# A fused attention and soft-mixture block: the inverse roots of q and k move from GpSimd to VectorE, and pointwise steps move between engines

### What does this kernel compute?

```python
def attn(x, Wq, Wk, Wv, gq, gk, Wo, bo, ln_w, ln_b):        # x: (16, 512, 256), 16 heads of 16
    x_norm = (x - mean(x)) / sqrt(var(x) + 1e-5) * ln_w + ln_b
    q = l2norm(split_heads(x_norm @ Wq))                     # t / max(sqrt(sum(t * t)), 1e-12), per head
    k = l2norm(split_heads(x_norm @ Wk))
    v = split_heads(x @ Wv)
    resonance = sigmoid((q @ k.T - 0.29514) * 15.0)          # per head, 512 x 512
    modulation = resonance * (q @ gq)[..., :, None] * (k @ gk)[..., None, :]
    return merge_heads(modulation @ v) @ Wo + bo

def ffn(x, gamma, beta, mu, scale, w1, b1, w2, b2):          # 16 experts of 16 slots, hidden 64
    xn = layernorm(x) * gamma + beta
    logits = (l2norm(xn) * scale) @ l2norm(mu, axis=0)       # (512, 256) for each of the 16 batches
    dispatch = softmax(logits, over the tokens)
    combine = softmax(logits, over the 256 slots)
    slot_in = dispatch.T @ xn
    return combine @ (gelu(slot_in @ w1 + b1) @ w2 + b2)

x1 = layernorm(x + attn(x))
out = layernorm(x1 + ffn(x1))
```

### What was edited?

The 128x32 power of `rn` leaves GpSimd. VectorE computes the same inverse roots in eight dependent 128x32 steps (a guess from the bits of the float, one quadratic and one cubic correction), laid between its other steps of the slot. The gated values, and the low parts of z and xn, go from VectorE to GpSimd; VectorE now waits for the low part of the chunk before ahead of writing z or xn again. The bias bo is no longer added by GpSimd to the residual input; a 32-row fp16 matmul puts it into the accumulation of the output projection. The sums of values come a slot earlier relative to their chunk. The dispatch weights are normalised half at j = 3 and half at j = 0, earlier in VectorE's list, and the split of the combine weights goes from the end of j = 0 to the middle of j = 1.

```diff
+GUESS_BITS = float(0x5F1FFFF9)
+STEP_SQUARE, STEP_ONE = -0.703952253, 0.703952253 * 2.38924456
+CUBIC_SCALE = 0.375 ** 0.5
+CUBIC_LINEAR, CUBIC_ONE = -1.25 / CUBIC_SCALE, 1.875
...
-                    sp.wait_ge(z_split, per_slot(i, 2 * c + 2, 2))
+                    sp.wait_ge(z_split, per_slot(i, c + 1))
...
+                def gate_values(i, c):
+
+                    b, j = c // TC, c % TC
+                    pool.wait_ge(gatek_ready, per_slot(i, c + 1))
+                    pool.wait_ge(v_shifted, per_slot(i, c + 1))
+                    if b >= 2 and j == 0:
+
+                        pool.wait_ge(pv_done, per_slot(i, 4 * TC * (b - 1), 4))
+                    nc.gpsimd.tensor_tensor(vpad[:, b % 2, j, :, :].rearrange("p a (o d) -> p a o d", d=HD)[:, :, 0:3:2, :],
+                                            v_raw[:, c % 4, 0:D].rearrange("p (a o d) -> p a o d", o=2, d=HD),
+                                            over(gate_k[:, c % 2, :].rearrange("p (a o) -> p a o", o=2), HD), ALU.mult)\
+                        .then_inc(v_gated, 1)
+
+                def split_z(i, c):
+                    pool.wait_ge(z_hi, per_slot(i, c + 1))
+                    nc.gpsimd.tensor_tensor(z_parts[:, c % 2, 1, :], z[:], z_parts[:, c % 2, 0, :], ALU.subtract).then_inc(z_split, 1)
+
+                def split_xn(i, c):
+                    b, j = c // TC, c % TC
+                    pool.wait_ge(xn_hi, per_slot(i, c + 1))
+                    nc.gpsimd.tensor_tensor(xn_parts[:, b % 2, j, 1, :], xn[:], xn_parts[:, b % 2, j, 0, :], ALU.subtract)\
+                        .then_inc(xn_split, 1)
...
+                    if chunk_ok(s + 4):
+                        gate_values(i, s + 4)
+                        if s % TC:
+                            add_values(i, s + 4)
                     if chunk_ok(s + 5):
                         key_gates(i, s + 5)
-                    c = s + 6
-                    if chunk_ok(c):
-
-                        pool.wait_ge(sums_clamped, per_slot(i, c + 1))
-                        if c >= 2:
-                            pool.wait_ge(qn_ready, per_slot(i, c - 1))
-                        power(rn[:, c % 2, :], sums[:, c % 2, :], 2 * H).then_inc(rn_ready, 1)
-                    c = s - 4
-                    if chunk_ok(c):
-
-                        if c == 0:
-                            pool.wait_ge(weight_loaded, 16 * WEIGHTS)
-                        pool.wait_ge(xr_loaded[c % 2], times(i, 16 * (c // 2 + 1), 16 * LOOP_SLOTS // 2))
-                        nc.gpsimd.tensor_tensor(xr[:, c % 2, :], xr[:, c % 2, :], bo_all[:], ALU.add)\
-                            .then_inc(xb_ready, 1)
+                    if chunk_ok(s + 8):
+                        split_z(i, s + 8)
                     c = s - 5
                     if chunk_ok(c):
+                        split_xn(i, c)
                         pool.wait_ge(xss_clamped, per_slot(i, c + 1))
                         if c >= 2:
 
                             pool.wait_ge(log_step, per_slot(i, c - 1))
                         power(xrn[:, c % 2:c % 2 + 1], xss[:, c % 2, 1:2], 1).then_inc(xrn_ready, 1)
 
-                    if chunk_ok(s + 3) and s % TC != 1:
-                        add_values(i, s + 3)
...
+                    nc.tensor.matmul(wo_bank(c), first_two[:], bo_parts[:], start=True, stop=False)
                     for k in range(KC):
                         last = nc.tensor.matmul(wo_bank(c), coll[:, b % 2, k, j * P:(j + 1) * P], wo[:, k, :],
-                                                start=(k == 0), stop=(k == KC - 1))
+                                                start=False, stop=(k == KC - 1))
                     last.then_inc(wo_ready, 1)
...
+                def split_bo():
+
+                    nc.vector.tensor_scalar(bo_hi, bo_all[0:32, :], W_SCALE, None, ALU.mult).then_inc(bo_step, 1)
+                    nc.vector.tensor_scalar(first_two[:], over(ident[0:32, 0], P), ident[0:32, 1:2], 1.0 / W_SCALE, ALU.add, ALU.mult)\
+                        .then_inc(bo_step, 1)
+                    dve.wait_ge(bo_step, 1)
+                    nc.vector.scalar_tensor_tensor(out=bo_low, in0=bo_all[0:32, :], scalar=W_SCALE, in1=bo_hi,
+                                                   op0=ALU.mult, op1=ALU.subtract).then_inc(bo_step, 1)
+                    dve.wait_ge(bo_step, 3)
+                    nc.vector.tensor_scalar(bo_low, bo_low, ident[0:32, 1:2], None, ALU.mult).then_inc(bo_step, 1)
+                    dve.wait_ge(bo_step, 4)
+                    nc.vector.scalar_tensor_tensor(out=bo_parts[:], in0=bo_hi, scalar=ident[0:32, 0:1], in1=bo_low,
+                                                   op0=ALU.mult, op1=ALU.add).then_inc(bo_step, 1)
...
                 def normalise(i, c):
                     dve.wait_ge(rstd_ready, per_slot(i, c + 1))
+                    if c >= 1:
+                        dve.wait_ge(z_split, per_slot(i, c))
...
-                    nc.vector.tensor_copy(z_parts[:, c % 2, 0, :], z[:]).then_inc(z_split, 1)
-                    dve.wait_ge(z_split, per_slot(i, 2 * c + 1, 2))
-                    nc.vector.tensor_tensor(z_parts[:, c % 2, 1, :], z[:], z_parts[:, c % 2, 0, :], ALU.subtract).then_inc(z_split, 1)
+                    nc.vector.tensor_copy(z_parts[:, c % 2, 0, :], z[:]).then_inc(z_hi, 1)
...
+                def inverse_root(i, c, step):
+
+                    n, r = sums[:, c % 2, :], rn[:, c % 2, :]
+                    if step == 0:
+                        dve.wait_ge(sums_clamped, per_slot(i, c + 1))
+                        if c >= 2:
+                            dve.wait_ge(gatek_ready, per_slot(i, c - 1))
+                        nc.vector.tensor_scalar(r.bitcast(I32), n.bitcast(I32), -0.5, GUESS_BITS, ALU.mult, ALU.add).then_inc(root_step, 1)
+                        return
+                    dve.wait_ge(root_step, per_slot(i, 7 * c + step, 7))
+                    if step == 1:
+                        nc.vector.scalar_tensor_tensor(out=root[:], in0=r, scalar=STEP_SQUARE, in1=r, op0=ALU.mult, op1=ALU.mult)\
+                            .then_inc(root_step, 1)
+                    if step in (2, 5):
+                        nc.vector.tensor_tensor(root[:], root[:], n, ALU.mult).then_inc(root_step, 1)
+                    if step == 3:
+                        nc.vector.scalar_tensor_tensor(out=r, in0=root[:], scalar=STEP_ONE, in1=r, op0=ALU.add, op1=ALU.mult)\
+                            .then_inc(root_step, 1)
+                    if step == 4:
+                        nc.vector.scalar_tensor_tensor(out=root[:], in0=r, scalar=CUBIC_SCALE, in1=r, op0=ALU.mult, op1=ALU.mult)\
+                            .then_inc(root_step, 1)
+                    if step == 6:
+                        nc.vector.scalar_tensor_tensor(out=root[:], in0=root[:], scalar=CUBIC_LINEAR, in1=root[:],
+                                                       op0=ALU.add, op1=ALU.mult).then_inc(root_step, 1)
+                    if step == 7:
+                        nc.vector.scalar_tensor_tensor(out=r, in0=root[:], scalar=CUBIC_ONE, in1=r, op0=ALU.add, op1=ALU.mult)\
+                            .then_inc(rn_ready, 1)
...
-                def gate_values(i, c):
...
-                        dve.wait_ge(xb_ready, per_slot(i, c + 1))
+                        dve.wait_ge(xr_loaded[c % 2], times(i, 16 * (c // 2 + 1), 16 * LOOP_SLOTS // 2))
...
-                def split_combine(i, b):
-
+                def split_combine(i, b, part):
+
+                    if part == 1:
+                        dve.wait_ge(comb_split, per_batch(i, 2 * b + 1, 2))
+                        nc.vector.scalar_tensor_tensor(out=comb_parts[:, :, 1, :], in0=logit[:, b % 2, :, :], scalar=W_SCALE,
+                                                       in1=comb_parts[:, :, 0, :], op0=ALU.mult, op1=ALU.subtract).then_inc(comb_split, 1)
+                        return
                     dve.wait_ge(row_exp, per_batch(i, TC * (b + 1), TC))
                     if b >= 1:
                         dve.wait_ge(comb_turned, per_batch(i, 16 * b, 16))
                     nc.vector.tensor_scalar(comb_parts[:, :, 0, :], logit[:, b % 2, :, :], W_SCALE, None, ALU.mult).then_inc(comb_split, 1)
-                    dve.wait_ge(comb_split, per_batch(i, 2 * b + 1, 2))
-                    nc.vector.scalar_tensor_tensor(out=comb_parts[:, :, 1, :], in0=logit[:, b % 2, :, :], scalar=W_SCALE,
-                                                   in1=comb_parts[:, :, 0, :], op0=ALU.mult, op1=ALU.subtract).then_inc(comb_split, 1)
...
-                def normalise_dispatch(i, b):
+                def invert_sums(i, b):
...
+                def normalise_dispatch(i, b, k):
+
+                    if k == 0:
+                        dve.wait_ge(esum_ready, per_batch(i, 2 * b + 2, 2))
+                        if b >= 1:
+                            dve.wait_ge(disp_turned, per_batch(i, 16 * b, 16))
```

(83 more changed lines are left out.)

### What did one profiled run look like?

One profiled execution on the slowest core, in us unless ns is written; L12 is line 12 of the kernel. 1 busy time (PEld: TensorE's weight loads), 2 busy tenths in 40 slices (PEclk: granted clock), 3 DMA queues, 4 the chain that ended last, 5 costly groups with the idle time before them and its releaser, 6 DMA issues.

```text
span 1030.0 us, 20586 instructions
## 1 busy us (share of the span) xinstructions
PE 873.4 (85%) x6004; PEld 355.4 (35%) x6004; DVE 790.8 (77%) x2361; ACT 685.2 (67%) x1012; POOL 782.6 (76%) x1243
## 2 busy tenths in 40 slices
PE   4479988898998979897989798989989897987875
PEld 2222223233433333242324232324333333354543
DVE  6676677888888877887888778888888882758855
ACT  0258867768586767675777667676868795833563
POOL 3998888888888878887888788888888852435444
PEclk9679999999899989898999899998999998998988
DMA  4354444365665655553546564646555656486992
GB/s 111 74 103 83 96 94 96 73 127 118 127 121 107 135 98 133 108 123 80 119 112 127 113 131 101 129 104 128 119 109 128 124 133 134 96 234 190 290 348 103
DMA packets 328027, 130.82 MB, mean 127 GB/s; under 512 B 280033, under 2 KB 323841, under 8 KB 327937
## 3 DMA queue, kind: packets, MB, share of 16 engines
q1 hardware_dynamic: 317152, 120.23, 52.6%
q10 hardware_dynamic: 10784, 9.58, 3.0%
HBM read 37.49 MB, written 25.17 MB: 61 GB/s over the span
## 4 chain that ended last, share of the span: by engine, by line
POOL 42%; issue 26%; DVE 13%; PE 10%; ACT 4%; SPq 2%; DMA 2%; POOLq 1%; DVEq 0%; ACTq 0%
POOL rn L513 16%; POOL xr L598 4%; POOL rstd L513 3%; POOL yrstd L513 3%; ACT res L683 2%; POOL value_acc L571 2%; POOL xrn L513 2%; PE f L1016 2%; PE coll_ps L882 1%; PE score L1117 1%; DMA xnT<-xn_parts 1%; POOL r L513 1%; PE f L908 1%; POOL yvar L519 1%; POOL v L527 1%
## 5 line engine op out<-in xcount | busy, mean ns | idle before, releaser
L683 ACT ACTIVATE res<-score 128x1024 f32<-128x1024 f32 x512 | 489.3, 1027 | 133.0 <-PE score L865 131.9
L513 POOL TENSOR_TENSOR rn<-sums,minus_half 128x32 f32<-128x32 f32 x64 | 362.1, 5658 | 6.3 <-DVE sums L1284 6.2
L882 PE MATMUL coll_ps<-res,vpad 128*32 128x512 f32 x2048 | 274.6, 609 | 0.0
L865 PE MATMUL score<-stack 64*128 64x512 f16 x1024 | 174.6, 393 | 37.6 <-ACT res L683 35.2
L865 PEld LDWEIGHTS score<-stack 64*128 64x128 f16 x1024 | 40.0, 94 | 218.4 <-ACT res L683 158.9
L908 PE MATMUL f<-wqk_hi,zT 128*128 128x512 f16 x256 | 91.9, 401 | 1.2 <-ACT gate_q L754 0.5
L908 PE MATMUL f<-wv_hi,zT 128*128 128x272 f16 x256 | 65.1, 316 | 20.7 <-DVE v_raw L1264 14.6
L519 POOL TENSOR_TENSOR yvar<-ymv,ln_eps 128x1 f32<-128x1 f32 x64 | 14.7, 230 | 85.3 <-DVE ymv L1354 85.3
L513 POOL TENSOR_TENSOR xrn<-xss,minus_half 128x1 f32<-128x1 f32 x64 | 42.1, 657 | 45.6 <-DVE xss L1383 45.6
L882 PEld LDWEIGHTS coll_ps<-res,vpad 128*32 128x32 f32 x2048 | 43.8, 109 | 78.9 <-issue 63.0
L971 PE MATMUL b<-wo,coll 128*128 128x256 f32 x248 | 69.9, 404 | 0.0
(11 more groups left out here) (188 smaller groups left out, 1793.9 us busy)
## 6 DMA issues: line engine op xcount, KB each, us to landing
xs<-in_L_attn_x_dram SPq DMA_DIRECT2D x64, 128.0 KB, 3.0
xr<-in_L_attn_x_dram SPq DMA_DIRECT2D x64, 128.0 KB, 2.3
x_scratch<-x SPq DMA_DIRECT2D x64, 128.0 KB, 2.1
combine_scratch<-combT SPq DMA_DIRECT2D x16, 512.0 KB, 3.5
out_dram<-res ACTq DMA_DIRECT2D x16, 512.0 KB, 5.4
stack<-x_scratch SPq DMA_DIRECT2D x8, 512.0 KB, 6.2
stack<-combine_scratch SPq DMA_DIRECT2D x8, 512.0 KB, 6.9
res<-x_scratch SPq DMA_DIRECT2D x8, 512.0 KB, 5.8
```

Of the source, the lines that this page charges most:

```text
L513: return nc.gpsimd.tensor_tensor(dst, src, minus_half[:, 0:n], ALU.pow)
L683: nc.scalar.activation(res[:, u, 2 * t:2 * t + 2, :], score_ps[t][:, :, :], ACT.Tanh, bias=-THRESH * SHARP / 2, scale=SHARP / 2).then_inc( ...
L865: last = nc.tensor.matmul(score_ps[t][:, odd, :], stack[rows, b % 2, 1, pair, k * P:(k + 1) * P], stack[rows, b % 2, 0, pair, :], start=Tr ...
L882: last = nc.tensor.matmul(coll_ps[32 * q:32 * q + 32, :], vpad[:, b % 2, k, pair, HD * odd:HD * odd + 2 * HD], res[:, 2 * (w // 2) + q // ...
```

### How fast was the old version?

| what | value |
|---|---|
| median of 3 runs | 1031.36 us (1030.82 to 1032.3) |
| the profiled execution's own time | 1031.85 us |
| its span | 1030.0 us |
| TensorE matmul busy | 873.4 us, 85% |
| VectorE busy | 790.8 us, 77% |
| ScalarE busy | 685.2 us, 67% |
| GpSimd busy | 782.6 us, 76% |
| chain that ended last | GpSimd 42%, issue 26%, VectorE 13%, TensorE 10%, ScalarE 4% |
| largest line in that chain | `rn` on GpSimd, L513, 16% |

### What was predicted before the run?

A GpSimd-VectorE loop was taken to set the 13.6 us slot; afterwards TensorE and VectorE stand close below it. Losing 1.05 us of TensorE idle a slot saves 67 us over 64 slots: 1031 - 67 = 964, rounded to 965 us, range 938 to 997.

### What happened to the run time?

New time over old: 1.0123, so slower.

The changed kernel takes 1044.2 us (median of 4 runs, 1042.18 to 1045.39) against 1031.09 us for the kernel before, measured on the same chip: ratio 1.0123, 95% interval 1.0104 to 1.0143. It is slower, where 965 us had been forecast.

What follows compares the result with a forecast made beforehand.

Steps and rivals of the forecast that it cites:

- a loop through GpSimd and VectorE sets the pace: Steady part: GpSimd (11.4 us a slot) and VectorE (11.3) set the 13.6 us slot; the change takes GpSimd to 7.3.
- VectorE's lump of batch steps: One slot of each batch: VectorE's ymv is up to 5.3 us late, TensorE stands up to 5.9 us for y.
- 11.3 - 1.25 + 1.5, about 11.5 us a slot of VectorE: VectorE's work a slot: loses three 128x256 steps of about 0.42 us, gains eight small ones of 0.19 us each.
- the credit of 1.25 us for moving work to GpSimd: VectorE, each slot: 1.25 us saved by giving three 128x256 steps of about 0.42 us to GpSimd.
- The 0.1 us for the bias matmul: TensorE gains one short matmul a slot, put at 0.1 us, taking it from 12.0 to 12.1 us.
- two thirds of TensorE's idle time goes: Of TensorE's 1.55 us idle a slot, 1.05 us goes; some stays where scores wait for the tanh.
- The prediction's own way to a slower kernel: Eight steps each wait out the one before; VectorE, also awaiting low parts, loops in 13.9 us: 1050 us, slower 0.04.
- The spread filled places where VectorE had waited for rstd: VectorE's lump of batch steps is spread and fills places where it waited for rstd; no separate size given.

### Why was the prediction wrong?

**The main cause of the slowdown: VectorE's steps stand still beside wide GpSimd steps. The prediction put this wait at nothing.** The change gave GpSimd three more 128x256 steps a slot that read memory (the gated values and the low parts of z and xn), 0.67 to 0.89 us each, and put VectorE's eight root steps right beside them. With these three replaced by powers over 3 columns, 1.0 us each on GpSimd, the changed kernel fell from 1044.2 to 1019.8 us, and VectorE's busy time from 12.30 to 10.90 us a slot with the same steps on it. With the three put back on VectorE, it took 1019.5 us. Both come out below the 1031.1 us of the kernel before. So the 25 us that separate a gain of 1.0 to 1.2% from a loss of 1.2% are this interference. Hit were steps with two tensors in memory as inputs (a root step 192 ns alone, 643 beside a wide step; xg 476 and 882) and steps from memory to memory with one input (the cast of z 294 and 547, the first root step 171 and, begun under a wide step, 618), as long as the GpSimd step began first. Root steps that began before the wide one kept their 183 ns. Left alone was what reads PSUM (the scaling of the logits, 473 and 472 ns, 21 of them beside a wide step) and the reduction of the squares (681 and 684, only 6).

The Trainium skill, "SBUF — State Buffer", section "Who interferes with whom", says this: GpSimd's memory ports are VectorE's second pair, a VectorE instruction with two inputs in memory contends with a GpSimd one that reads memory, a cast, a copy or a `tensor_scalar` can too under conditions, and the one that starts second is blocked. The trace agrees in which steps were hit, in which were not, and in the part that the order plays. The page also says that the pair is held for the whole instruction. That isn't borne out for the powers: during GpSimd's 5.6 us powers in the kernel before, 137 two-input VectorE steps of 128x256 ran from start to end, in 416 to 481 ns each, their usual time. The measurement decides: a long power over 32 columns doesn't stand in VectorE's way. What tells a power from a wide step here was not tested.

**The step "a loop through GpSimd and VectorE sets the pace" failed for the steady part.** It rested on GpSimd's 11.4 us of work in a 13.6 us slot; the profile's chain, too, named GpSimd for 42%. With the power left out of the kernel before and one VectorE step in its place, GpSimd's work halved to 6.0 us a slot and the time fell by 0.6% only, 1031 to 1026 us, all of it ahead of the 17th chunk; the steady slot stayed at 13.5 to 13.7 us. VectorE's lump of batch steps kept TensorE waiting for y just as long (5.8 us instead of 5.9 at most). With the lump alone spread and the power kept, the time fell by 0.3%, and VectorE then waited for GpSimd's xr, 29 us of 400 instead of 8. Two limits lay at nearly the same height, and taking away either moves the pace to the other. With both taken away, and the bias moved too (the changed kernel with only the first root step), the time was 1009.4 us, 22 us less, where the two alone brought 5 and 3.

**The sum "11.3 - 1.25 + 1.5, about 11.5 us a slot of VectorE" lacked a term.** The eight steps were priced at 0.19 us each, and alone they do take 0.17 to 0.20 us. With the three GpSimd steps narrow, VectorE was busy 10.90 us a slot with all eight on it, less than forecast. In the changed kernel the eight took 2.59 us, xg 0.33 us more and the cast of z 0.20, and VectorE was busy 12.30 us (a held step overlaps its forerunner, so the parts add up to more). The missing term is the difference, 1.40 us a slot: the credit of 1.25 us for moving work to GpSimd was more than eaten by what the move did to the steps that stayed. The 0.1 us for the bias matmul had no row behind it; it took 0.28 us, but TensorE's busy time stayed at 12.0 us a slot.

**The step "two thirds of TensorE's idle time goes" failed as well, and by more than the interference.** The forecast slot was 12.5 us. TensorE is busy 12.0 us a slot before and after, so the slot hangs on its idle time: 1.50 us before, of which 0.91 was the wait for y and 0.52 the wait of scores for the tanh. The forecast left 0.5 us, the tanh alone. The tanh's part stayed at 0.52 in every kernel here. But in the changed kernel y still took 0.68, and new waits came up: 0.26 for VectorE's scaling of the logits (0.16 with the spread alone), 0.11 for its values and 0.09 for the DMA transposes of xn; together 1.67 us. Without the interference the slot stops at 13.22 to 13.24 us all the same. With the three steps on VectorE, 0.24 us for y and 0.35 for the logits remain; with them narrow on GpSimd, 0.27 for y and 0.30 for the DMA transposes of xn. The lowest time tried, the changed kernel with seven of eight root steps left out, was 1009.4 us; nothing here came near 965. So of the 79 us by which the forecast was off, about 25 are the interference, and most of the rest is this idle time, forecast at 0.5 us a slot and found at 1.2 even without it (0.7 us in 64 slots, 45 us).

**The prediction's own way to a slower kernel, each root step waiting out the one before and VectorE a full loop of its own, gave the right side and nearly the time (1050 us) by another mechanism.** VectorE was the engine that TensorE waited for, 1.05 of its 1.67 us of idle time in a slot, as it had been before the change with 0.95 of 1.50. But it isn't a full loop (busy 12.30 of 13.68 us), the steps didn't wait for each other (VectorE idles at most 1.0 us of 400 ahead of any of them), they were stretched, and no wait of VectorE for a low part shows in the trace. GpSimd's wait for ymv, 112 us of 400 after and 44 before, is no sign of it: with the three steps narrow it was 109.5 us in a kernel 24 us faster.

The roots put alone into the kernel before cost 5.2%: 1083.9 us, with the lump still there. VectorE's plain load counts in this: the last seven steps take 1.3 us a slot. But so does the interference: xg came to stand under GpSimd's addition of the bias and took 0.38 us more. The changed kernel escapes this by the spread, the bias on TensorE, which takes that wide GpSimd step away, and the earlier value sums. The spread filled places where VectorE had waited for rstd, as forecast: 21.1 us of 400 before, 11.3 after, and 10.0 with the spread alone. How much of the time each of them gives back beside the roots stays open.

### What carries over to other kernels?

Work taken from VectorE and given to GpSimd isn't free for VectorE: price it as if VectorE's neighbouring steps with two inputs in memory, and its casts, waited out the GpSimd step whenever that one starts first, and place wide GpSimd steps next to VectorE steps that read PSUM or reduce. It cost 1.40 us a slot of VectorE's time here, for 1.25 us of work moved. Before trusting a chain that names one engine, replace that engine's longest step by a token in one run; here halving the work of the engine with 42% of the chain was worth 0.6%. Then ask what the engine that limits the loop idles for, wait by wait: each wait that is to go needs its own reason, and a wait that goes lets the one behind it show. Two engines that each wait for the other's last step bind alike, and a change that relieves one while loading the other needs the second one's slack counted first.

### What did the runs show of the hardware?

- Interference between VectorE and GpSimd comes in both directions. GpSimd's one-column power for xrn took 646 ns in the kernel before and 1075 in the changed one, where it starts beside VectorE's two-input product for qn (in one slot the power stands at 508.23 us for 1.00 us, and qn from 507.98 for 0.68 us).
- It doesn't go by how long the GpSimd step is: powers of 1.0 us over 3 columns left the root steps that ran within them at 171 to 192 ns in the mean, wide steps of 0.67 to 0.89 us stretched root steps that began under them to 612 to 677 ns.
- A 128x32 step with two inputs in memory, one that takes 0.19 us by itself, can stand for 0.65 us. The root steps that began under a wide GpSimd step ended about 0.05 us after it, so in proportion the loss is largest for short steps: in the changed kernel 2.4 of the eight root steps in a slot took over 0.35 us.
- The order decides: of the same step, 59 that began before the wide GpSimd step took 183 ns, 5 that began under it 626 ns.
